# Softmax sums turned through DRAM, and five strips of normalised products

**Profiler page.** The page is one execution under the profiler, slowest core; times in us unless marked ns, Lnnn a source line. Parts: engine busy times, 40 slices in busy tenths (PEclk is TensorE's granted clock), DMA queues, the critical chain, the costliest instruction groups (busy, mean ns, idle before and its releaser), DMA issues.

```text
span 718.9 us, 13944 instructions
## 1 busy us (share of the span) xinstructions
PE 571.6 (80%) x4711; PEld 346.3 (48%) x4712; DVE 427.3 (59%) x861; ACT 332.5 (46%) x625; POOL 330.8 (46%) x483
## 2 busy tenths in 40 slices
PE   1978687668769978898659798786888799898992
PEld 1544353334335435354225345343246678787882
DVE  4664437969996795976985885762223243343441
ACT  3463553146655655656434564655652232333330
POOL 5556111223433443443422474985732655565651
PEclk9999799979999999999879999998999899999997
DMA  4798786752312431512411342523683323233310
GB/s 132 203 232 173 233 282 201 240 178 85 106 52 86 131 104 54 162 53 83 134 52 54 111 145 82 190 98 108 220 304 99 92 89 98 89 103 111 106 48 1
DMA packets 79687, 92.14 MB, mean 128 GB/s; under 512 B 10562, under 2 KB 68867, under 8 KB 79623
## 3 DMA queue, kind: packets, MB, share of 16 engines
q1 hardware_dynamic: 69264, 69.82, 32.3%
q0 software_dynamic: 6672, 17.91, 7.6%
q10 hardware_dynamic: 3696, 3.67, 1.9%
HBM read 49.60 MB, written 40.18 MB: 125 GB/s over the span
## 4 chain that ended last, share of the span: by engine, by line
PE 45%; DVE 26%; POOL 10%; issue 7%; ACT 5%; DMA 4%; SPq 2%; POOLq 0%; DVEq 0%; ACTq 0%
DVE mx L821 12%; PE ps L1236 10%; PE ps L1137 8%; PE ps L1248 8%; PE ps L1041 6%; PE ps L1123 4%; POOL sorted_rows L552 3%; POOL yn L549 3%; PE ps L1112 3%; DVE mx L816 3%; PE ps L1093 2%; POOL pr_all L575 2%; ACT pr_all L705 2%; ACT pr_all L633 2%; DVE rec_wide L840 1%
## 5 line engine op out<-in xcount | busy, mean ns | idle before, releaser
L705 ACT ACTIVATE pr_all<-ps 128x512 f32<-128x512 f32 x320 | 181.0, 598 | 187.7 <-PE ps L1112 185.9
L821 DVE TENSOR_REDUCE mx<-ps 128x2 f32<-128x768 f32 (+1 forms) x192 | 156.3, 858 | 32.6 <-PE ps L1093 31.9
L575 POOL TENSOR_SCALAR_AFFINE_SELECT pr_all<-pr_all 128x384 f32<-128x384 f32 x128 | 64.4, 528 | 164.9 <-ACT pr_all L705 164.8
L1112 PE MATMUL ps<-qs,ks 128*128 128x512 f16 (+2 forms) x448 | 114.6, 328 | 12.8 <-ACT pr_all L705 5.3
L1090 PE MATMUL ps<-maxmask,idb 128*128 128x256 bf16 (+1 forms) x320 | 83.0, 259 | 44.1 <-DVE mx L821 31.1
L1093 PE MATMUL ps<-ks,qs 128*128 128x384 f16 (+3 forms) x512 | 114.3, 309 | 0.0
L1123 PE MATMUL ps<-pr_all,vt 128*17 128x512 f32 (+3 forms) x1024 | 86.4, 458 | 11.2 <-POOL pr_all L578 11.2
L1236 PE MATMUL ps<-pr_all,xnp 128*128 128x128 f16 x960 | 82.6, 225 | 0.7 <-DVE pr_all L994 0.6
L1137 PE MATMUL ps<-wp,yn 128*128 128x256 f32 x256 | 69.9, 401 | 13.6 <-DVE xr L846 8.0
L1236 PEld LDWEIGHTS ps<-pr_all,xnp 128*128 x960 | 68.0, 98 | 14.8 <-issue 1.7
L715 ACT ACTIVATE pr_all<-ps 128x512 f32<-128x512 f32 x40 | 23.9, 597 | 107.6 <-PE ps L1236 95.4
(11 more groups left out here) (178 smaller groups left out, 847.2 us busy)
## 6 DMA issues: line engine op xcount, KB each, us to landing
qs<-q_parts SPq DMA_DIRECT2D x64, 100.0 KB
ks<-k_parts SPq DMA_DIRECT2D x64, 96.0 KB
sorted_rows<-ecmp POOLq DMA_DIRECT2D x1, 5160.0 KB, 21.1
pr_all<-sorted_rows SPq DMA_DIRECT2D x40, 129.0 KB, 2.1
k_parts<-pr_all SPq DMA_DIRECT2D x16, 256.0 KB, 3.0
q_parts<-pr_all SPq DMA_DIRECT2D x16, 256.0 KB, 2.8
xr<-in_L_attn_x_dram SPq DMA_DIRECT2D x8, 512.0 KB, 4.2
w_h<-in_L_ffn_W_dram SPq DMA_DIRECT2D x16, 256.0 KB, 3.4
```

The costliest lines, as they stand in the source:

```text
L575: pool.affine_select(out=v, in_=v, compare_op=ALU.is_ge, fill=0.0, base=0, pattern=[[0, 3], [1, P]], channel_multiplier=-1).then_inc(sel_m ...
L705: act.activation(dst, src, ACT.Exp, scale=SCORE).then_inc(exp_made, 1)
L821: last = dve.tensor_reduce(mx[:, n1 % 2, :, 2 * g + c, t], ps[:, 2 * (u % 2):2 * (u % 2) + 2, c0:c0 + w], AX, ALU.max)
L1112: last = pe.matmul(out, ks[:, p, c, t * P:(t + 1) * P], rhs, start=True, stop=True, skip_group_check=True)
```

**Old kernel.**

| what | value |
| --- | --- |
| time, median of 3 runs | 724.56 us (723.79 to 729.54) |
| the profiled execution | 720.95 us, span 718.9 us |
| busy, share of the span | PE 80%, DVE 59%, ACT 46%, POOL 46% |
| chain that ended last, by engine | PE 45%, DVE 26%, POOL 10%, issue 7% |
| largest lines of that chain | row maxima L821 12%, PE L1236 10%, L1137 8% |

**Task.**

```python
B, S, E, H, D = 8, 512, 256, 16, 16
xn = layernorm(x)
k, q, v = split(xn @ W_kqv + b_kqv)                        # 16 heads of 16
attn = softmax(q @ k.T / 4 + alibi_bias_and_causal_mask)   # per head
y = attn @ v                                               # b h s d -> b s (h d)
attention = y @ W_proj + b_proj
# top-capacity routing of the 4096 tokens to 8 experts, gelu in between
ffn = gate * (gelu(xn @ W1[e], exact) @ W2[e])
out = x + attention + ffn
```

**Patch.** The strips `yn` become five, used in turn over all groups, so a strip is written again after the projections of the row that used it five groups before. `rec_wide` has two buffers. For the first 28 groups (`SPREAD`) the sums go another way: ScalarE's queue stores the four sum rows (512 values each) to DRAM, SyncE's queue loads them back as 128 x 16, DVE takes the reciprocal of that, SyncE's queue stores it and loads each head's row into 32 partitions by four broadcast loads. The last 4 groups keep the transposes. `yt` now lies in memory of `ks`. SyncE's `shift_rows` is issued earlier in its loop.

```diff
+YN = NG + 1
+SPREAD = NG * (B - 1)
+    sum_d, inv_d = [nc.dram_tensor(n, [2, HG, S], F32, kind="Internal").ap() for n in ("sums", "inverses")]
-        yt = sb("yt", [P, S // 32, 32], F32)
-        rec_wide = sb("rec_wide", [P, S], F32)
-        yn = sb("yn", [P, NG, S], F32)
+        sums = sb("sums_spread", [P, S // 32], F32)
+        rec_wide = sb("rec_wide", [P, 2, S], F32)
+        yt = ks[:, 0, 0:2].rearrange("p c n -> p (c n)").bitcast(F32).rearrange("p (a b) -> p a b", b=32)
+        yn = sb("yn", [P, YN, S], F32)
...
+            def spread_sums(G):
+                sp.wait_ge(sum_out[G % 2], 16 * (G // 2 + 1))
+                after(sp, inv_made, G)
+                sp.dma_start(sums[:, :], sum_d[G % 2].rearrange("j (c w) -> (j c) w", w=S // 32)).then_inc(sum_in, 16)
+            def spread_inverses(G):
+                sp.wait_ge(inv_made, G + 1)
+                after(sp, rec_in[G % 2], 64 * (G // 2))
+                sp.dma_start(inv_d[G % 2].rearrange("j (c w) -> (j c) w", w=S // 32), rec[:, :]).then_inc(inv_out, 16)
+                sp.wait_ge(inv_out, 16 * (G + 1))
+                after(sp, y_normal, G - 1)
+                for j in range(HG):
+                    sp.dma_start(rec_wide[32 * j:32 * j + 32, G % 2, :], inv_d[G % 2, j].partition_broadcast(32)
+                                 ).then_inc(rec_in[G % 2], 16)
...
                     q = NQ * (n + 1) + g
+                    spread = 0 <= NG * n + g - 2 < SPREAD
+                    if spread:
+                        spread_sums(NG * n + g - 2)
                     if NQ < q <= NQ * X:
                         store_quarter(q - 1)
                     if NQ * X > q + 1 and q > NQ:
                         load_quarter(q + 1)
+                    if g == 3 and n < B - 1:
+                        shift_rows(n + 1)
+                    if spread:
+                        spread_inverses(NG * n + g - 2)
...
-                    if g == 3 and n < B - 1:
-                        shift_rows(n + 1)
...
             def normalise(G):
-                pool.wait_ge(rec_made, G + 1)
-                if G % NG == 0 and G:
-                    pool.wait_ge(pj_made, TB * (G // NG))
-                pool.tensor_tensor(yn[:, G % NG, :], ysb[:, G % 2, :], rec_wide[:, :], ALU.mult).then_inc(y_normal, 1)
+                if G < SPREAD:
+                    pool.wait_ge(rec_in[G % 2], 64 * (G // 2 + 1))
+                else:
+                    pool.wait_ge(rec_made, G - SPREAD + 1)
+                if G >= YN:
+                    pool.wait_ge(pj_made, TB * ((G - YN) // NG + 1))
+                pool.tensor_tensor(yn[:, G % YN, :], ysb[:, G % 2, :], rec_wide[:, G % 2, :], ALU.mult).then_inc(y_normal, 1)
...
+            def send_sums(G):
+                act.wait_ge(y_copied, G + 1)
+                after(act, sum_in, 16 * (G - 1))
+                act.dma_start(sum_d[G % 2], ysb[D:P:32, G % 2, :]).then_inc(sum_out[G % 2], 16)
...
                         if k == 8 and G >= 1:
                             copy_y(G - 1)
+                        if k == 9 and 1 <= G <= SPREAD:
+                            send_sums(G - 1)
...
             def invert(G):
                 dve.wait_ge(y_copied, G + 1)
+                dve.wait_ge(inv_out, 16 * SPREAD)
...
+            def invert_spread(G):
+                dve.wait_ge(sum_in, 16 * (G + 1))
+                after(dve, inv_out, 16 * G)
+                dve.reciprocal(rec[:, :], sums[:, :]).then_inc(inv_made, 1)
...
-                        if k == 2 and NG * n + g >= 2:
+                        if k == 6 and 0 <= NG * n + g - 2 < SPREAD:
+                            invert_spread(NG * n + g - 2)
+                        if k == 2 and NG * n + g - 2 >= SPREAD:
                             invert(NG * n + g - 2)
...
                 for g in groups:
-                    last = pe.matmul(dst, yn[:, g, t * P:(t + 1) * P], wp[:, g, :], start=(begin and g == 0),
+                    last = pe.matmul(dst, yn[:, (NG * n + g) % YN, t * P:(t + 1) * P], wp[:, g, :], start=(begin and g == 0),
```

More of the change, by code:

```diff
@@ L173, in layer @@
         bvs = w_low[:, :, :].rearrange("p a b -> p (a b)").bitcast(F32)[:, 0:NG * 32].rearrange("p (g c) -> p g c", g=NG)
-        posi = rec_wide[:, :].bitcast(I32)
+        posi = rec_wide[:, 0, :].bitcast(I32)
         c_rows = ysb[:, 0, :].bitcast(F16)[:, 0:S]
@@ L253, in layer @@
         rec_made = sem("rec_made")
+        sum_out, sum_in, inv_made, inv_out, rec_in = sems("sum_out"), sem("sum_in"), sem("inv_made"), sem("inv_out"), sems("rec_in")
         consts = sem("consts")
@@ L839, in invert @@
                 after(dve, y_normal, G)
-                dve.transpose(rec_wide[:, :], rec[:, :, None].broadcast_to([P, S // 32, 32])
+                dve.transpose(rec_wide[:, G % 2, :], rec[:, :, None].broadcast_to([P, S // 32, 32])
                               ).then_inc(rec_made, 1)
+            def invert_spread(G):
+                dve.wait_ge(sum_in, 16 * (G + 1))
+                after(dve, inv_out, 16 * G)
+                dve.reciprocal(rec[:, :], sums[:, :]).then_inc(inv_made, 1)
             def residual(n, t, src):
```

**Predicted.** TensorE, DVE and the two-deep score banks were taken to limit each other in attention. DVE regains about 53 us in 280, but TensorE's idle time caps the gain: 724.6 - 28 gives 697 us, range 680 to 714.

**After the run.** The edit cost 2.5% of the run time.

The changed kernel took 745.46 us (median, 741.41 to 748.74) where the kernel before took 727.6 us beside it: ratio 1.0254, 95% interval 1.0222 to 1.0285. It was forecast at 697 us. The profiled execution has a span of 740.7 us; DVE's busy share fell from 59% to 53%, TensorE's from 80% to 77%.

A forecast was written before the change was run, and what follows sets the result against it.

The forecast's parts named there:

- Neither TensorE nor DVE was full, and each waited for the other: Attention stage, 210 to 410 us: TensorE busy 164.2 and DVE 155.6 of 200 us, each often waiting for the other's last piece.
- DVE gets back two transposes per group, about 39 us, and that is worth time: Attention stage: two transposes per group, 0.711 and 0.697 us, leave DVE 28 of 32 times, about 39 us; the reciprocal stays.
- A fifth strip takes away GpSimd's wait for the projections and DVE's behind it: At each new row: a free strip ends GpSimd's 21.0 us wait; two inverse buffers end DVE's 21.7 us behind it.
- TensorE goes to 92% busy, worth 28 us: Attention stage: TensorE's 164.2 us fill 92% of 178.5 us, saving 21.5 in 200, about 28 over some 300 us.
- The hops (store and load of the sums, store and broadcast of the inverses) cost about 4.2 us on either side of the reciprocal and hide in groups of 12 us: SyncE's and ScalarE's queues, per group: two hops each side of DVE's reciprocal, about 4.2 us each, should hide in 12 us.
- Slower, if it comes, by some 2 us in every group, 738 us: Late hops hold DVE's reciprocal some 2 us per group, strips reach projections late: about 738 us; slower by over 1%: 0.08.

**Why the prediction was wrong.**

The main cause of the outcome is that the change put its small transfers into SyncE's one order of issue, where they stand behind larger ones and behind waits. The fifth strip by itself made the kernel 15 us faster (710.9 us, 0.980 of the kernel before); the rest of the change, the way of the softmax sums through DRAM in place of the transposes, took this back and more: 745.5 - 710.9 = 34.6 us. Of these, 16.2 us are one place. In row 7 the load of 8 KB of sums followed four weight loads of 2 MB in the same queue, landed 15.0 us after its issue, and TensorE stood 22.4 us for the strip made from it. Issuing the weights one group later brought the kernel to 729.3 us. Another 13.4 us came back (715.9 us) when, besides, the sums were fetched before the end-of-row store and loads (alone this added nothing to the moved weights: 730.3 us), and, for rows 0 to 5, that store and the load of x went to ScalarE's queue, so that SyncE no longer waited for the store's landing. Which of the two it was, the wait or the two transfers fewer, was not parted. The last 5 us are within what the intervals leave open. The likeliest place for them is the store of x plus attention of row 6, which in this last kernel still followed the moved weights: it took 9.76 us, against 2.9 us with the strips alone. That it would give the 5 us back is not shown, since moving it too was not tried.

Point by point:

- *Neither TensorE nor DVE was full, and each waited for the other.* Right as a description: 164 and 156 of 200 us busy.
- *DVE gets back two transposes per group, about 39 us, and that is worth time.* The first half holds, the second fails. DVE's busy time from 160 to 490 us fell from 257.5 to 224.9 us, but its idle time before the row maxima, behind TensorE, doubled (22.1 to 43.1 us from 180 to 460 us), and TensorE still stood 30.6 us for those maxima from 160 to 490 us, against 33.0 before and 23.8 with the strips alone. With SyncE relieved too, the kernel without transposes took 715.9 us and the one with them and five strips 710.9, so 33 us less of DVE's work bought no time. TensorE did stand less for DVE's maxima (13.9 against 23.8 us from 160 to 490 us), but more for ScalarE's exponentials and for GpSimd's causal cut and strips (18.4 against 4.0 us). Whether the transposes were covered all along, or the hops that replace them eat what they give, is not parted.
- *A fifth strip takes away GpSimd's wait for the projections and DVE's behind it.* Right: with the strip alone these fell from 21.0 to 0.0 and from 21.7 to 6.7 us, and the 15 us are the part of the forecast gain that was real.
- *TensorE goes to 92% busy, worth 28 us.* This was assumed from its idle time, not read from what ended that idle time. It stayed at 165 of 200 us, and even the strips alone reach 283 of 330, 86%.
- *The hops (store and load of the sums, store and broadcast of the inverses) cost about 4.2 us on either side of the reciprocal and hide in groups of 12 us.* This is the step that failed. It priced every transfer by the 2.1 us in which 129 KB loads of the later expert stage landed, and left out where each is issued. The broadcasts did land in 2.0 us. But DVE stood 25.2 us for sums, six times, five of them at the turn of a row, where SyncE fetched them some 6 us after they had been sent, and in row 7 the load took 15.0 us. Fetching the sums earlier alone changed nothing (747.2 us): the wait moved from DVE's sums to GpSimd's inverses (29.9 to 48.0 us), which go through the same order.
- *Slower, if it comes, by some 2 us in every group, 738 us.* The sum as written does not come out at 738: 724.6 + 28 x 2 - 39 is 741.6 us, and the lost overlap has no number. The end was the right kind, a strip late for the projections, but it came as one stand of 22.4 us and at the turns of rows, and the 39 us set against it brought no time; only the strips' 15 us were there to set against the loss.

**What to carry to other kernels.**

Price a new small transfer by its place in the issuing engine's order: what is issued before it in the same queue, which waits the engine passes first, and how much of that engine's time is spent standing ready (here 171 us before, 42.8 after). Work taken off an engine that also waits for others need not be worth time (here 33 us of DVE's work bought none). When a change has two parts, the one that needs no new resource is to be measured by itself.

**What the runs showed of the hardware.**

A 2 MB load issued behind others held its issuing engine for 3.64 and 5.20 us, and the 8 KB load behind them for 5.53 us, where the same load otherwise took 0.34 us to issue (median): issuing behind large loads also costs the issuing engine's time. In the 22.4 us stand, in which TensorE did nothing, its granted clock fell to the lower level: it was 0.50 of full speed, 1.2 GHz, from 530 to 543.5 us, and 1.00, 2.4 GHz, from 546 to 550 us, when TensorE had worked again since 541.3. The first four projection products behind the stand took 2.04 us, four of the same kind 1.07 us at 547.3 us.
